# Two quarters of A^T sent for by ScalarE, and the first X in two transfers

### What is the reference?

```python
# L0: graph convolution over the batches of x (16, 512, 128), adj (512, 512)
A_norm = A + eye(n)
deg = sum(A_norm, axis=0) + sum(A_norm, axis=1) - diagonal(A_norm)
dinv = rsqrt(deg)
A_hat = A_norm * dinv[:, None] * dinv[None, :]
agg = einsum('nm,bmd->bnd', A_hat, features)
h = relu(batchnorm(agg @ W1.T + b1, g1, be1))
out = batchnorm(h @ W2.T + b2, g2, be2)
x = layernorm(x + out)
# L1: eight Euler steps
h = x @ fc_in_w.T + fc_in_b
f = sigmoid(alpha)[:, None] * 0.5 * (adj @ h - h) + h @ (w * clip(d, 0, 1) @ w.T) - h + x
h = h + f / 8            # 8 times
return layernorm(x + h)
```

### What was edited?

ScalarE issues the transfers of the second and the last quarter of A^T as its first instructions, and SyncE those of the first and third. X[0] comes in two transfers: its first 128 elements behind the third quarter, the other 384 when the second quarter is in. VectorE's scaling of the first block waits for the small one alone. ScalarE's root of the degree no longer has the rounding of X[0] ahead of it; the rounding leaves out the first block and stands behind the first of three Ah_hi roundings. TensorE takes two products with X_lo later among those of batch 0.

```diff
+        x0_first_in = sem("x0_first_in")
@@ sync
             sp.dma_start(vec[:], vectors).then_inc(vec_in, 16)
-            for t in range(T):
+            for t in range(0, T, 2):
                 sp.dma_start(A_T[:, t], adj_t[t]).then_inc(adj_t_in[t], 16)
-            sp.dma_start(x_tile(0), x[0]).then_inc(x_arrived(0)[0], 16)
+            sp.dma_start(x_tile(0)[:, 0:RAW * D], x[0][:, 0:RAW * D]).then_inc(x0_first_in, 16)
+
+            sp.wait_ge(adj_t_in[1], 16)
+            sp.dma_start(x_tile(0)[:, RAW * D:], x[0][:, RAW * D:]).then_inc(x_arrived(0)[0], 16)
 
             sp.wait_ge(adj_t_in[T - 1], 16)
             sp.dma_start(x_tile(1), x[1]).then_inc(x_arrived(1)[0], 16)
@@ scalar
+            for t in range(1, T, 2):
+                act.dma_start(A_T[:, t], adj_t[t]).then_inc(adj_t_in[t], 16)
             act.activation(al, vec[:, AL:AL + T], ACT.Sigmoid).wait_op(vec_in, 16, GE).then_inc(al_ready, 1)
...
-            act.activation(X_hi[:, 0], x_tile(0), ACT.Copy).wait_op(*x_arrived(0), GE).then_inc(X0_hi_ready, 1)
             act.activation(sd, deg, ACT.Sqrt).wait_op(deg_ready, 1, GE).then_inc(sd_ready, 1)
 
             act.wait_ge(dinv_ready, 1)
             for t in AH_HI_ORDER:
                 act.activation(Ah_hi[:, t], A_T[:, t], ACT.Copy, scale=dinv[:, t:t + 1]).wait_op(
                     eye_added, t + 1, GE).then_inc(Ah_hi_ready, 1)
+                if t == AH_HI_ORDER[0]:
+                    act.activation(X_hi[:, 0, RAW * D:], x_tile(0)[:, RAW * D:], ACT.Copy).wait_op(
+                        *x_arrived(0), GE).then_inc(X0_hi_ready, 1)
@@ vector
-            dve.wait_ge(x_arrived(0)[0], 16)
+            dve.wait_ge(x0_first_in, 16)
@@ tensor, batch 0
                 product(0, 1, X_hi, Ah_hi, *ah_high(1))
-                product(0, 1, X_lo, Ah_hi, X0_split, 1)
                 product(0, 2, X_hi, Ah_hi, *ah_high(2))
-                product(0, 2, X_lo, Ah_hi)
                 product(0, 1, X_hi, Ah_lo, *ah_low_ready(1))
                 product(0, 3, X_hi, Ah_hi, *ah_high(3))
+                product(0, 1, X_lo, Ah_hi, X0_split, 1)
+                product(0, 2, X_lo, Ah_hi)
                 product(0, 3, X_lo, Ah_hi)
```

### Where does the old version spend its time?

One profiled execution on the slowest core, in us unless ns is written; L12 is line 12 of the kernel. 1 busy time (PEld: TensorE's weight loads), 2 busy tenths in 40 slices (PEclk: granted clock), 3 DMA queues, 4 the chain that ended last, 5 costly groups with the idle time before them and its releaser, 6 DMA issues.

```text
span 163.7 us, 2432 instructions; the slowest of 8 cores (162.9 to 163.7 us)
## 1 busy us (share of the span) xinstructions
PE 158.9 (97%) x795; PEld 129.1 (79%) x795; DVE 110.8 (68%) x226; ACT 107.0 (65%) x231; POOL 68.5 (42%) x69
## 2 busy tenths in 40 slices
PE   7999999999999999999999999999999999999991
PEld 6958688888888888888676656678789889999990
DVE  2488489986866768989999999889982133120343
ACT  5677899999788888656599999905761123200341
POOL 5150699969999998977700000331220000000000
PEclk9999999999999999999999999999999999999999
DMA  6779723211204000000000000000000000000003
GB/s 90 230 142 288 248 71 123 66 64 57 71 19 178 2 0 0 0 2 4 0 0 0 0 0 0 6 0 0 0 0 4 0 0 0 4 0 0 0 14 118
DMA packets 3900, 7.38 MB, mean 45 GB/s; under 512 B 432, under 2 KB 1072, under 8 KB 3760
## 3 DMA queue, kind: packets, MB, share of 16 engines
q1 hardware_dynamic: 3888, 7.22, 15.4%
HBM read 6.69 MB, written 0.52 MB: 44 GB/s over the span
## 4 chain that ended last, share of the span: by engine, by line
PE 97%; DVE 1%; ACT 0%; issue 0%
PE banks L1090 50%; PE banks L1156 8%; PE banks L1157 8%; PE banks L1160 8%; PE banks L1270 6%; PE banks L1121 3%; PE banks L1116 2%; PE banks L1279 2%; PE banks L1211 1%; PE banks L1316 1%; PE banks L1318 1%; PE banks L1322 1%; PE banks L1104 1%; PE banks L1173 1%; PE banks L1110 1%; PE banks L1295 1%
## 5 line engine op out<-in xcount | busy, mean ns | idle before, releaser
L1156 PE MATMUL banks<-Ah_hi,X_hi 128*128 128x512 f32 x56 | 21.9, 390 | 0.0
L1157 PE MATMUL banks<-Ah_lo,X_hi 128*128 128x512 f32 x56 | 21.8, 390 | 0.0
L402 POOL TENSOR_TENSOR X_lo<-X_ring,X_hi 128x512 fp32r<-128x512 f32 x12 | 18.4, 1532 | 7.2 <-ACT X_hi L495 7.2
L829 DVE TENSOR_TENSOR ag_lo<-ag,ag_hi 128x512 fp32r<-128x512 f32 x15 | 16.9, 1124 | 5.0 <-ACT ag_hi L539 3.9
L833 DVE BATCH_NORM_STATS2 st<-zT 128x6 f32<-128x512 f32 x28 | 19.1, 681 | 1.1 <-ACT zT L546 1.1
L640 ACT ACTIVATE zT<-zT,small 128x1024 f32<-128x1024 f32 (+1 forms) x18 | 18.5, 1086 | 0.4 <-DVE small L895 0.4
L546 ACT ACTIVATE zT<-banks 128x512 f32<-128x512 f32 x32 | 17.4, 594 | 0.6 <-DVE st L843 0.5
L825 DVE TENSOR_TENSOR ag<-banks,dinv_row 128x512 f32<-128x512 f32 x16 | 11.0, 685 | 6.6 <-PE banks L1160 6.6
L1050 DVE TENSOR_TENSOR V_lo<-banks,V_hi 128x256 fp32r<-128x256 f32 x12 | 4.7, 423 | 15.6 <-ACT V_hi L714 15.6
L714 ACT ACTIVATE V_hi<-banks 128x256 fp32r<-128x256 f32 x12 | 4.4, 383 | 16.2 <-PE banks L1090 16.2
L1160 PE MATMUL banks<-Ah_hi,X_lo 128*128 128x512 f32 x56 | 15.0, 389 | 0.0
(11 more groups left out here) (219 smaller groups left out, 425.1 us busy)
## 6 DMA issues: line engine op xcount, KB each, us to landing
X_ring<-x SPq DMA_DIRECT2D x14, 256.0 KB, 2.8
A_T<-adj_t SPq DMA_DIRECT2D x4, 256.0 KB, 4.7
A_n<-adj SPq DMA_DIRECT2D x1, 1024.0 KB, 8.8
X_own<-x SPq DMA_DIRECT2D x2, 256.0 KB, 3.4
out<-y_out SPq DMA_DIRECT2D x4, 128.0 KB, 1.8
raw<-weights SPq DMA_DIRECT2D x1, 320.0 KB, 5.7
vec<-vectors SPq DMA_DIRECT2D x1, 73.5 KB, 1.9
```

Source lines behind the costliest of these rows:

```text
L402: pool.tensor_tensor(X_lo[:, b % 2], x_tile(b), X_hi[:, b % 2].bitcast(F32), ALU.subtract).wait_op(X_hi_ready, b, GE).then_inc(X_split, 1)
L829: dve.tensor_tensor(ag_lo[:, b % 2], ag_32[:, b % 2], ag_hi[:, b % 2].bitcast(F32), ALU.subtract).wait_op(ag_hi_ready, b + 1, GE).then_inc ...
L1156: pe.matmul(bank[b % 2], X_hi[:, b % 2, k], Ah_hi[:, t], start=t == 0, stop=False)
L1157: pe.matmul(bank[b % 2], X_hi[:, b % 2, k], Ah_lo[:, t], start=False, stop=False)
```

### How fast was the old version?

| what | value |
|---|---|
| time before, median of 3 runs | 166.61 us (166.24 to 167.11) |
| the profiled execution's own time | 165.25 us |
| its span, slowest core (all cores) | 163.7 us (162.9 to 163.7) |
| mean granted clock of the cores | 0.997 to 1.000 |
| TensorE / VectorE / ScalarE / GpSimd busy | 97% / 68% / 65% / 42% |
| the vectors are in, ScalarE starts on them | 2.99 us |
| one DMA issue on SyncE (L352) | 0.43 us |
| ScalarE rounds X[0], 128x512 (L515) | 0.61 us, from 9.11 us |
| reciprocal of the root (L792) ends | 10.63 us |
| TensorE on the power chain (L1104, L1186) until | 10.88 us |
| first product of Ah (L1121) takes TensorE | at 12.26 us |

### Did it help?

The edit cost 1.7% of the run time.

| what | before | changed |
|---|---|---|
| median of 4 runs each | 166.43 us (165.38 to 167.11) | 168.97 us (167.94 to 169.37) |
| ratio, 95% interval | 1 | 1.0166 (1.0128 to 1.0204) |
| profiled execution, its own time | 165.25 us | 167.94 us |
| spans of the cores | 162.9 to 163.7 us | 164.4 to 166.4 us |

A forecast was written before the change was run, and what follows sets the result against it. The prediction took TensorE to bound the kernel, busy for 97% of the span. It summed 0.1 us at the front and 0.3 us behind the weights to 0.4 us less, 166.2 us, with a range of 165.3 to 167.3 us.

The forecast's parts named there:

- TensorE bounds the start and the degrees do not wait for data: First 20 us: TensorE holds the chain, VectorE's last row sums run back to back; the front yields about 0.1 us.
- the last quarter, sent earlier from another queue, may land over 1 us sooner: Transfers of A^T: the last quarter may land over 1 us sooner from another queue, and the weights with it.
- the sum: Whole kernel: 0.1 us at the front plus 0.3 us behind the weights, 0.4 us less, 166.2 us.
- the weights then land sooner and ScalarE's idle of 0.85 us ahead of them yields 0.3 us: ScalarE's wait for the weights: X's rounding moves into it, some 0.3 us is left for ag_hi, about that for TensorE.
- X's new order fits, since X_hi at 11.9 us meets a TensorE busy until 12.26: Products of Ah: X_hi, rounded later, comes at about 11.9 us while TensorE is busy until 12.26, so it fits.
- the two issues ahead of ScalarE's table load are hidden: ScalarE's start: two issues of 0.43 us, partly in 0.64 us of idle; wTd, ready at 3.58, is taken at 4.43.
- the 0.2 us allowed for: ScalarE's sigmoid: the two added issues were to make it come some 0.2 us later, hidden by wTd's slack.
- The way to a slower kernel that it named: Start: second quarter shares DMA engines, vectors land about 1 us after 2.99, power chain moves, about 167.4 us; slower had 0.16.

### Why was the prediction wrong?

The main cause: ScalarE's transfers got ahead of what is needed first. With two quarters sent for by ScalarE from 1.06 us on, as much had been moved by 8 us as before (1.27 and 1.22 MB on the slowest core), but in another order. The second quarter came first (by 3.86 us on that core), and the first one, which the transposes and column sums need first, at 7 to 8 us, where before it was in by 4.6 to 5.9. The vectors, needed before that, came 0.03 to 1.45 us later. TensorE idled for both, and on half of the cores it worked at half rate (1.2 instead of 2.4 GHz) until some time between 10 and 12 us. With ScalarE's two issues alone the kernel took 1.3% more than before; with them undone and all else kept, 0.25% more.

Worked out from the ratios (1.66% in all, about 2.7 us): the half rate 1.3 us (with more idle products, and nothing else, the ratio fell from 1.0166 to 1.0086); the late rounding of X[0], with the new order of the products, about 0.4 us (ratio 1.0025 without the second queue, and 0.25 + 0.15 us in the two groups of products concerned); the remaining 1.0 us is the lateness itself, in keeping with the cores without half rate, which start the first product of A^T with the scaled X 1.0 to 1.5 us later than before. With the first quarter sent for first, by ScalarE, and the second by SyncE, the loss fell from 1.66% to 0.96%; with more idle products on top, to 0.40%.

The steps of the prediction, one by one:

- That TensorE bounds the start and the degrees do not wait for data: true of core 0 of the kernel before, whose lines it read; on cores 2, 4 and 7 TensorE waited 0.22 to 0.45 us for the last quarter. But it was used as if the arrival of the first quarter were given. That had slack of up to 1.7 us (in by 4.6 us on core 0, transposed from 6.36); the change used up all of it.
- That the last quarter, sent earlier from another queue, may land over 1 us sooner: this step failed, and with it the sum. The prediction priced what ScalarE's transfers gain and put what they push back, apart from the vectors, at nothing. The last quarter came 0.1 to 0.9 us sooner on the eight cores, and the column sums of the first began 1.6 to 3.2 us later. The Trainium skill, "DMA: Bandwidth & Descriptors", section "Queues, rings and completion order", states it as a rule: SyncE's and ScalarE's queues are rings on the same 16 DMA engines, and each engine takes turns between them. The trace agrees: from 1 to 4 us ScalarE's queue moved 0.30 MB and SyncE's 0.21 MB on the slowest core.
- That the weights then land sooner and ScalarE's idle of 0.85 us ahead of them yields 0.3 us: that idle was core 0's (cores 4 and 7 had 0.34 and 0.61 us, the other five none). Core 3 of the kernel before rounds W1 at 13.76 us with no wait, and its six products behind it ran back to back in 1.36 us. In the changed kernel they take 1.48 to 1.54 us on all cores. On core 0 that is a gain of 0.4 us, on five of the eight cores a loss of some 0.15.
- That X's new order fits, since X_hi at 11.9 us meets a TensorE busy until 12.26: right for X_hi and silent on what follows: GpSimd makes the remainder X_lo from it, 1.17 us, and TensorE waits for that. The 21 products of Ah took 5.05 instead of 4.80 us.
- That the two issues ahead of ScalarE's table load are hidden: the issues themselves were: ScalarE's sigmoid waited for the vectors, not for the table, also after the change (0.24 to 1.23 us on the eight cores). That TensorE takes wTd (the scaled matrix of the first power product) too late to notice its delay was not: the vectors were later than the 0.2 us allowed for, and on four of the eight cores TensorE idled 0.45 to 0.79 us for wTd.
- The way to a slower kernel that it named, ScalarE's transfer delaying the vectors, came in part: wTd starts at 3.82 to 4.81 us instead of 3.30 to 4.01. It was given the price of its delay. Most of its real price is the clock: with the first quarter early but one core's vectors late, that core alone had the half rate and the kernel was 0.96% slower; with idle products over the gap it was 0.40%. The same thought, put to the first quarter, gives the late quarter of the slowest cores.

The range, 165.3 to 167.3 us, held no case with TensorE at half rate after a gap, though the kernel starts with idle products that keep TensorE busy.

What stays open: why exactly some cores are at half rate and others with a like gap are not, and how much of the half rate goes back to the late vectors and how much to the late quarter. In the profiled execution with ScalarE's issues behind its sigmoid, all eight cores idled for 0.80 to 2.15 us ahead of the second quarter, and the twelve transposes behind it ran at full rate (1.50 to 1.51 us, against 2.31 to 2.53 on two cores at half rate in the changed kernel). That kernel's loss is then the wait itself. Its slowest core (span 166.1 us) started the products of Ah last, at 14.00 us, and read a granted clock of 0.95 from 100 to 120 us, as one other core did; the reason for that was not followed.

### What carries over to other kernels?

Before a transfer is moved to a second queue, list the transfers in flight by who needs them first: here the added bytes came out of those. The first one needed is best first in its queue, with no large transfer of another queue beside it. Slack at the head of the critical engine is not free either; where it is used up, the engine loses the wait and may lose its clock, and what counts is the slowest of eight cores. When an operation is moved later, follow it to the last engine that works on its result.

### What did the runs show of the hardware?

- Two hardware queues shared the DMA engines: of two 256 KB transfers sent for at 1.06 and 1.49 us from two queues, one was in by 3.86 us and the other at about 8 us (changed kernel, core 3). With one queue the transfer sent for at 1.49 us was in by 5.11 us (kernel before, core 3).
- Two queues had moved more by 4 us (0.35 to 0.53 MB on the eight cores, against 0.16 to 0.37 with one), but no more by 8 us (1.12 to 1.27 against 1.12 to 1.32).
- With the first quarter early, the one core of eight whose TensorE idled for 0.63 us behind its first idle products was still at half rate at 8.20 us (1.06 us for the pair of power products); the seven others, which idled 0.36 us at most there, took 0.60 to 0.66 us, as did all cores of the kernel before.
- A wait did not always cost the clock: behind 1.92 us of waiting, core 3 of the changed kernel came back at half rate, while with ScalarE's issues behind its sigmoid eight cores came back at full rate behind 0.80 to 2.15 us.
- The mean granted clock can read 1.000 on a core whose products run at half rate for more than 3 us (cores 2 and 4, changed kernel). Durations of like products tell it.
